# Ternary weights of the down projection quantised behind the last attention tile instead of among the tiles

## The chip, the cores and the metric

One Trainium2 chip; the program runs on its 8 cores, each with one sequence of the batch (512 positions, width 256) and all the weights. The metric is device time in microseconds of the slowest core. Engine names are those of the profile: PE is TensorE (PEld its weight loads), DVE is VectorE, ACT is ScalarE, POOL is GpSimd, SP is the queue of SyncE that issues most DMAs.

## The reference, cut

What is computed for each sequence is an attention layer with a residual and then a gated feed-forward with a residual. The weights of the feed-forward are quantised to three values first, in groups of 64 neighbouring elements:

```python
def ternary_quant(w_fp32, g=64):
    w = w_fp32.astype(jnp.bfloat16)
    w_g = w.reshape(-1, g)
    scale = jnp.clip(jnp.mean(jnp.abs(w_g), axis=-1, keepdims=True), 1e-08, None)
    q = jnp.clip(jnp.round(w_g / scale), -1, 1)
    w_hat = (q * scale).reshape(w.shape)
    return w + jax.lax.stop_gradient(w_hat - w)

x = x + attention(layernorm(x), wq, wk, wv, wo, rel_pos)     # 32 heads of 8, relative bias
x = x + ffn(layernorm(x), ternary_quant(w_gate_up), ternary_quant(w_proj))
#   ffn: gate, up = split(x @ w_gate_up.T); h = silu(gate) * up; rms_norm(h) @ w_proj.T
```

## The kernel before, in words

**Attention.** The 32 heads go in 16 pairs `u`. Each pair has 8 score tiles (128 queries x 512 keys, 4 query blocks for each of two heads). For each tile TensorE makes the scores (L864, letter T), and VectorE adds the bias and takes the row maximum (L774); three PSUM banks take the tiles in turn. When a pair's 8 maxima are there, GpSimd splits them into three bf16 parts (`split_max`, L736 to L739), TensorE transposes them (L871, letter M), ScalarE copies them, and a DMA puts them into rows of `q_op`. Then the transposed scores, already shifted by their maxima, are made anew (L886, letter S) with the near part of the bias (L896, letter N), ScalarE takes the exponential (L815), and TensorE multiplies with the values (L917, letter V), per group of two pairs.

**Quantisation.** The weights come in 12 chunks `b` of 128 x 512: chunks 0 to 7 (`GU_STEPS`) are gate and up, chunks 8 to 11 the down projection. One chunk takes: Abs and Sign on ScalarE (`magnitudes`, L267 and L268); the group sums, 4 matmuls with blocks of ones, on TensorE (`group_sums`, L273, letter Q), which take one turn of the three score banks; the scale on VectorE (`scales`, L281); the comparison |w| > scale/2 on VectorE (`over_half`, L286), which reads scale and |w|, both in SBUF; and on GpSimd four elementwise products or sums of 128 x 512 (`difference`, L291 and L292, then `signed`, L296 and L297), each linked to the one before by a semaphore.

**What sets the order.** TensorE's order is written by hand as letters: `OPENING` once, then `ROUND` over and over, each letter taking the next item of its kind (`tensor_order`, L75). `ROUND` has 16 T and two Q. ScalarE walks the same list. VectorE does the tiles in order; ahead of a tile it does the scale of the sum that was placed there (`SUM_AT`) and, three tiles on, the comparison (`OVER_AT`). `MAGS_AT` (L72) puts `magnitudes` of chunk b ahead of tile 3 of pair 2 + b. GpSimd does `split_max(u)` and then all of a chunk whose sum lies in pair u; the loads of the raw weights are issued from its queue. The last chunk's sum lies ahead of tile 5 of pair 14.

**Behind the last tile.** VectorE goes on with `earlier_groups` (L1057): the reciprocals of the softmax sums of the first six groups, two instructions (L1061), and their products (L1062), each with both operands in SBUF. It then normalises the seventh and the last group (`normalise`, L1070 and L1071), whose results TensorE transposes back (L1214) before the output projection (`project`, L1227). For each of four row tiles t: `moments(t)` on VectorE, `layer_root(t)` on GpSimd (L1028), `norm(t)` on VectorE (a scaling L1100, a cast L1104, a subtraction L1105 with both operands in SBUF), the transposes (L1242) and ScalarE's copy. Matmuls on zeros (`fill`, L1235) stand between them.

**Feed-forward.** 16 steps n, in two halves of 256 columns: `gate_up(n)` (L1255), Silu on ScalarE (L1171), `hidden(n)` on VectorE (L1114), `down(n - 1)` (L1268). The squares (L1182) go to GpSimd, which adds them up (L1044, L1047) for the mean square. TensorE waits for all 12 chunks (`hat_ready`, L1288) ahead of everything behind the attention. VectorE's order at its start is `moments` 0, 1, `norm` 0, 1, `moments` 2, 3, `hidden(0)`, `norm(2)`, `hidden(1)`, `norm(3)`, `hidden(2)` (L1130 to L1143).

Of the kernel before, what the change touches and what calls it, by code (L numbers as in the profile page):

```python
# [12 lines left out]
P = 128  # L13
# [16 lines left out]
PARTS = 3  # L30
# [31 lines left out]
           "STFNTFTFSTFTFNTFMSTFNTFTFSTFTFNTF"  # L62
           "STFQNTFMSTFNTTSTNVTSTNVTQSTMNVTSTNVTSTNTSTNTQSTNTMSTNTSTNVTSTNVT")

ROUND = "STNVTTMSNQSTTNVTSNTTSNTSMNTSTQVNTTSTNVTT"

OVER_AFTER = 3


RAW_AFTER = {0: 0, 1: 1, 3: 2, 5: 3, 7: 4, 9: 5}  # L70

MAGS_AT = {(2 + b, 3): b for b in range(STEPS)}  # L72


def tensor_order():  # L75

    order, done = [], {letter: 0 for letter in "TSNVMQFvp"}

    def last(letter):
        return {"T": NP * UNIT, "S": T * NP, "N": T * NP, "V": NG * T, "M": NP, "Q": STEPS}.get(letter, NP * UNIT)  # L80

    def place_in_order(letter):
        n = done[letter]
        if n == last(letter) or letter == "M" and done["T"] < UNIT * (n + 1):
            return
# [12 lines left out]
    return order  # L98
# [5 lines left out]
TILES_AHEAD = {b: sum(turn[0] == "tile" for turn in TURNS[:TURN_OF["sum", b, 0]]) for b in range(STEPS)}  # L104

SUM_AT = {divmod(n, UNIT): b for b, n in TILES_AHEAD.items()}

# [3 lines left out]
def bank_of(*turn):  # L111
    return TURN_OF[turn] % SCORE_BANKS
# [30 lines left out]
def build(nc, x, wqk_t, wv_t, wo_t, rel_x, w_gu, w_p, fixed, out):  # L143
    with ExitStack() as ctx:
# [94 lines left out]
def quantisation(nc, d, sb, sem):  # L239


    ps, w_raw = d["ps"], d["w_raw"]
    w_abs = sb("w_abs", [P, MAG_BUFS, WB], BF16)
    w_sgn = sb("w_sgn", [P, MAG_BUFS, WB], BF16)
    w_scale = sb("w_scale", [P, 2, WB], BF16)
    w_over = sb("w_over", [P, 2, WB], BF16)
    w_dif = sb("w_dif", [P, WB], BF16)
    signs_ready = sem("signs_ready")
# [3 lines left out]
    hat_ready = d["hat_ready"] = sem("hat_ready")  # L252

    def result(b):

        if b < GU_STEPS:
            block = WB * (b // RAW_STEPS)
            return d["w_guT"][:, b % RAW_STEPS, block:block + WB]
        first = (b - GU_STEPS) * WB // D
        return d["w_pT"][:, first:first + WB // D, :].rearrange("p j o -> p (j o)")  # L260

    def magnitudes(act, b):
        act.wait_ge(d["raw_in"][b // RAW_STEPS], 16)

        if b >= MAG_BUFS:
            act.wait_ge(hat_ready, b - MAG_BUFS + 1)
        nc.scalar.activation(w_abs[:, b % MAG_BUFS], w_raw[:, b], ACT.Abs).then_inc(signs_ready, 1)  # L267
        nc.scalar.activation(w_sgn[:, b % MAG_BUFS], w_raw[:, b], ACT.Sign).then_inc(signs_ready, 1)  # L268

    def group_sums(pe, b, bank):  # L270
        pe.wait_ge(signs_ready, 2 * b + 1)
        for c in range(0, P, STRIP):
            last = nc.tensor.matmul(ps[c:c + STRIP, bank, :], d["grp_ones"][:, c:c + STRIP], w_abs[:, b % MAG_BUFS],  # L273
                                    start=True, stop=True, skip_group_check=True)
        last.then_inc(sums_done, 1)

    def scales(dve, b, bank):
        dve.wait_ge(sums_done, b + 1)
        if b >= 2:
            dve.wait_ge(hat_ready, b - 1)  # L280
        nc.vector.tensor_scalar(w_scale[:, b % 2], ps[:, bank, :], 1.0 / QG, 1e-8, ALU.mult, ALU.max  # L281
                                ).then_inc(scale_ready, 1)

    def over_half(dve, b):
        dve.wait_ge(scale_ready, b + 1)
        nc.vector.scalar_tensor_tensor(out=w_over[:, b % 2], in0=w_scale[:, b % 2], scalar=0.5 + 2.0 ** -9,  # L286
                                       in1=w_abs[:, b % MAG_BUFS], op0=ALU.mult, op1=ALU.is_lt).then_inc(over_ready, 1)

    def difference(chain, b):
        chain.eng.wait_ge(over_ready, b + 1)  # L290
        chain.link(nc.gpsimd.tensor_tensor(w_dif[:], w_scale[:, b % 2], w_abs[:, b % MAG_BUFS], ALU.subtract))  # L291
        chain.link(nc.gpsimd.tensor_tensor(w_dif[:], w_abs[:, b % MAG_BUFS], w_dif[:], ALU.add))  # L292

    def signed(chain, b):
        chain.eng.wait_ge(signs_ready, 2 * b + 2)
        chain.link(nc.gpsimd.tensor_tensor(w_dif[:], w_dif[:], w_over[:, b % 2], ALU.mult))  # L296
        nc.gpsimd.tensor_tensor(result(b), w_dif[:], w_sgn[:, b % MAG_BUFS], ALU.mult).then_inc(hat_ready, 1)  # L297

    return {"magnitudes": magnitudes, "group_sums": group_sums, "scales": scales, "over_half": over_half,
            "difference": difference, "signed": signed}  # L300


def project_qkv(nc, d, sb, sem, x, wqk_t, wv_t, wo_t, rel_x, w_gu, w_p, fixed):
# [348 lines left out]
def attention(nc, d, sb, sem, out, quantise):  # L652
# [75 lines left out]
    def gpsimd(pool, chain):  # L728
# [220 lines left out]
def feed_forward(nc, d, sb, sem, out, w_guT, w_pT, cT, sums_T, probs, ctx_in, ctx_sb, last_ctx):  # L949
# [75 lines left out]
    def gpsimd(pool, chain):  # L1025
# [39 lines left out]
    def vector(dve, chain):  # L1065
# [131 lines left out]
    def tensor(pe):  # L1197
# [175 lines left out]
```

## Time and profile before

| | |
|---|---|
| median of 3 runs | 188.95 us (188.57 to 189.25) |
| the profiled execution | 188.84 us |
| its slowest core | span 187.1 us (8 cores: 184.9 to 187.1) |
| PE busy | 175.2 us (94%) |
| DVE busy | 142.7 us (76%) |
| ACT busy | 108.8 us (58%) |
| POOL busy | 105.9 us (57%) |
| chain that ended last | PE 69%, DVE 14%, issue 5%, ACT 4%, DMA 4% |

The span runs from the first to the last instruction of a core; the execution's own time is 1.7 us more. The shares are averages over stages: about 0 to 70 us projections and the opening of the attention, 70 to 133 us the steady rounds, 133 to 150 us the last pairs and the output projection, 150 to 184 us the feed-forward. In a timeline a line is one instruction or a run of like ones: start, length, engine, line of the kernel, operation, destination and sources, and, in brackets, idle time before it and what ended it. Matmuls that follow each other overlap in the timeline; the chain gives what each adds. All times of rows are from the slowest core, core 3.

### The profile page before, as it was taken

To read this page: it belongs to the slowest core of one execution; us is meant where nothing else is said; L and a number is where in the kernel's file an instruction comes from. 1 tells how busy PE (TensorE), PEld (TensorE's weight loads), DVE (VectorE), ACT (ScalarE), POOL (GpSimd) and SP (SyncE) were. 2 spreads that over 40 slices of the span, in tenths; PEclk is the share of its full clock that TensorE was granted. 3 is DMA by queue.
4 is the path that set the end of the run, shared out by engine and by line. 5 is a ranking of instruction groups with operands and counts; after the bars stand their busy time and mean duration, and the time that the engine had idled before them with its cause. 6 is when DMAs were issued, how large, how long until landed. Compare 5 with 4: busy or idle time off the path is not lost.

```text
span 187.1 us, 5562 instructions; the slowest of 8 cores (184.9 to 187.1 us)
## 1 busy us (share of the span) xinstructions
PE 175.2 (94%) x2193; PEld 91.2 (49%) x2193; DVE 142.7 (76%) x384; ACT 108.8 (58%) x169; POOL 105.9 (57%) x175
## 2 busy tenths in 40 slices
PE   2989999999999999999999999999989999999992
PEld 1754533232445344444444434444433658888881
DVE  1847985888999999999999999999991597123212
ACT  2125213254759869979979799667788134542430
POOL 5630654162358979989899998889400124433341
PEclk9999999999999999999999999999999999999997
DMA  5759433706462331724425343001000000001001
GB/s 122 222 19 160 131 102 109 212 29 176 155 201 71 118 95 31 208 87 103 145 94 153 113 127 121 30 7 66 26 4 0 0 4 0 0 0 60 0 2 56
DMA packets 9099, 15.70 MB, mean 84 GB/s; under 512 B 1544, under 2 KB 5937, under 8 KB 9073
## 3 DMA queue, kind: packets, MB, share of 16 engines
q1 hardware_dynamic: 7697, 11.63, 23.1%
q0 software_dynamic: 944, 3.41, 5.9%
q8 instruction: 17, 0.28, 0.7%
q10 hardware_dynamic: 432, 0.30, 0.7%
q14 instruction: 9, 0.07, 0.1%
HBM read 10.72 MB, written 3.67 MB: 77 GB/s over the span
## 4 chain that ended last, share of the span: by engine, by line
PE 69%; DVE 14%; issue 5%; ACT 4%; DMA 4%; POOL 2%; POOLq 0%; DVEq 0%; ACTq 0%
PE ps L886 11%; PE ps L864 11%; DVE ps L774 9%; PE ps L917 9%; PE ps L1255 7%; PE ps L1268 7%; PE ps L896 4%; PE ps L617 3%; DMA q_op<-max_rows 2%; PE ps L642 2%; ACT probs L815 2%; PE ps L924 2%; PE ps L1227 2%; PE ps L273 2%; PE ps L871 1%
## 5 line engine op out<-in xcount | busy, mean ns | idle before, releaser
L774 DVE CUSTOM_DVE_ANT_0 ps<-ps,toep 128x512 f32<-128x512 f32 x128 | 85.4, 718 | 5.3 <-PE ps L864 4.1
L815 ACT ACTIVATE probs<-ps 128x1024 f32<-128x1024 f32 x64 | 64.9, 1025 | 21.8 <-PE ps L896 21.1
L864 PE MATMUL ps<-k_op,q_op 72*32 72x512 bf16 x480 | 44.0, 381 | 0.2
L886 PE MATMUL ps<-q_op,k_op 123*32 123x512 bf16 x512 | 39.8, 380 | 1.2 <-ACT probs L815 0.7
L917 PE MATMUL ps<-probs,v_st 128*16 128x512 f32 x256 | 33.2, 592 | 0.0
L864 PEld LDWEIGHTS ps<-k_op,q_op 72*32 72x32 bf16 x480 | 12.8, 94 | 22.6 <-DVE row_max L774 11.8
L896 PEld LDWEIGHTS ps<-near_t,hot 96*32 96x32 bf16 x512 | 14.3, 96 | 13.4 <-issue 5.0
L896 PE MATMUL ps<-near_t,hot 96*32 96x160 bf16 (+2 forms) x512 | 20.6, 228 | 0.0
L886 PEld LDWEIGHTS ps<-q_op,k_op 123*32 123x32 bf16 x512 | 13.2, 96 | 13.7 <-issue 4.7
L1114 DVE TENSOR_TENSOR probs<-probs,ps 128x256 f32<-128x256 f32 x16 | 6.7, 420 | 15.3 <-PE ps L1255 13.7
L774 DVE DVE_READ_ACCUMULATOR2_ANT row_max<- 128x1 f32 x128 | 18.3, 143 | 0.0
L1268 PE MATMUL ps<-w_pT,probs 128*128 128x256 f32 x64 | 16.7, 383 | 0.0
L1255 PE MATMUL ps<-xnT,w_guT 128*128 128x256 f16 x128 | 16.4, 273 | 0.0
L1047 POOL TENSOR_TENSOR probs<-probs 128x256 f32<-128x256 f32 x12 | 8.7, 725 | 13.1 <-ACT probs L1182 13.1
L736 POOL CAST max_parts<-row_max 128x8 bf16<-128x8 f32 x16 | 5.4, 337 | 17.9 <-DVE row_max L774 17.8
L1171 ACT ACTIVATE probs<-ps 128x256 f32<-128x256 f32 x16 | 6.2, 385 | 15.5 <-PE ps L1255 15.5
L292 POOL TENSOR_TENSOR w_dif<-w_abs,w_dif 128x512 bf16<-128x512 bf16 x12 | 13.9, 1158 | 0.9
L296 POOL TENSOR_TENSOR w_dif<-w_dif,w_over 128x512 bf16<-128x512 bf16 x12 | 13.9, 1158 | 0.9
L1255 PEld LDWEIGHTS ps<-xnT,w_guT 128*128 128x128 bf16 x128 | 12.4, 98 | 3.5 <-ACT xnT L1164 0.5
L291 POOL TENSOR_TENSOR w_dif<-w_scale,w_abs 128x512 bf16<-128x512 bf16 x12 | 13.9, 1156 | 0.0
L1028 POOL TENSOR_TENSOR rstd<-var_eps,consts 128x1 f32<-128x1 f32 x4 | 2.5, 629 | 19.1 <-DVE var_eps L1093 19.1
L1268 PEld LDWEIGHTS ps<-w_pT,probs 128*128 128x128 f32 x64 | 10.9, 190 | 1.0
(129 smaller groups left out, 241.3 us busy)
## 6 DMA issues: line engine op xcount, KB each, us to landing
q_op<-parts_scr SPq DMA_DIRECT2D x8, 288.0 KB
k_op<-parts_scr SPq DMA_DIRECT2D x24, 96.0 KB
w_raw<-in_w_gu POOLq DMA_DIRECT2D x4, 512.0 KB, 5.9
parts_scr<-split SPq DMA_DIRECT2D x12, 128.0 KB, 3.0
ctx_scr<-ctx_sb SPq DMA_DIRECT2D x6, 256.0 KB, 4.0
w_raw<-in_w_p POOLq DMA_DIRECT2D x2, 512.0 KB, 6.4
wqk<-in_wqk_t SPq DMA_DIRECT2D x2, 384.0 KB, 6.5
x_sb<-in_x SPq DMA_DIRECT2D x2, 256.0 KB, 4.1
```

The lines of the kernel that those rows point to most:

```text
L291: chain.link(nc.gpsimd.tensor_tensor(w_dif[:], w_scale[:, b % 2], w_abs[:, b % MAG_BUFS], ALU.subtract))
L292: chain.link(nc.gpsimd.tensor_tensor(w_dif[:], w_abs[:, b % MAG_BUFS], w_dif[:], ALU.add))
L296: chain.link(nc.gpsimd.tensor_tensor(w_dif[:], w_dif[:], w_over[:, b % 2], ALU.mult))
L774: nc.vector.tensor_tensor_reduce(out=ps[:, bank, :], in0=ps[:, bank, :], in1=toep[:, P * qt:P * qt + S][:, ::-1], scale=1.0, scalar=-3.0e3 ...
L815: nc.scalar.activation(probs[:, T * pair + kt], ps[:, bank:bank + 2, :], ACT.Exp).then_inc(exp_done, 1)
L864: last = nc.tensor.matmul(ps[c:c + STRIP, bank_of("tile", u, i), :], q_op[0:QK_ROWS, head, P * qt + c:P * qt + c + STRIP], k_op[0:QK_ROWS, ...
L886: last = nc.tensor.matmul(ps[c:c + STRIP, shift_bank(u, kt) + s, :], k_op[0:ALL_ROWS, head, P * kt + c:P * kt + c + STRIP], q_op[0:ALL_ROW ...
L896: last = nc.tensor.matmul(ps[32 * j:32 * j + 32, shift_bank(u, kt) + s, lo:hi], hot[:], near_t[:, off:off + hi - lo], start=False, stop=Tr ...
L917: last = nc.tensor.matmul(ps[32 * h:32 * h + VW, CTX_BANK, :], v_st[:, kt, GH * g + h, :], probs[:, T * (h // 2) + kt, h % 2, :], start=(k ...
L1047: nc.gpsimd.tensor_tensor(sq_sum, sq_sum, squares[n % 2], ALU.add).then_inc(sq_added, 1)
L1255: last = nc.tensor.matmul(ps[:, banks[n % 2], 0:HALF_S], w_guT[:, i % C, first:first + P], x_T[:, i, cols], start=(i == 0), stop=(i == 2 * ...
L1268: last = nc.tensor.matmul(ps[:, DOWN[half][v], 0:D], hidden_T[n % 3][:, P * v:P * v + P], w_pT[:, j, :], start=(j == 0), stop=(j == NF - 1 ...
```

## The change

`ROUND` loses its second Q, so one sum stands in each round, and chunks 0 to 7 (gate and up) spread over the places that twelve had. The four sums of the down projection (`LATE`, chunks 8 to 11) are taken only when all 16 maximum transposes are placed: there each leftover T of the round becomes a Q. They come behind near 14,1 (sum 8), behind shifted 14,2 (9 and 10) and behind values 6,3 (11). VectorE does the four scales behind the last tile, then the comparisons of chunks 8 and 9, then `earlier_groups`; the comparisons of 10 and 11 stand in the feed-forward, ahead of `hidden(0)` and of `hidden(1)`. On GpSimd `difference` waits for the scale alone and `signed` for the comparison; behind the last `split_max` it does all of 8 and 9 and the difference of 10, the difference of 11 between `layer_root` 1 and 2, and signed 10 and 11 behind `layer_root(3)`. The late chunks have buffers of their own, in `rest` and `split`, which hold query and key parts early on. TensorE waits for chunks 0 to 7 behind the attention, and for one of chunks 8 to 11 ahead of each second `down` of the first half. `magnitudes` of the chunks are spread up to pair 14.

```diff
-ROUND = "STNVTTMSNQSTTNVTSNTTSNTSMNTSTQVNTTSTNVTT"
+ROUND = "STNVTTMSNQSTTNVTSNTTSNTSMNTSTVNTTSTNVTT"
...
-MAGS_AT = {(2 + b, 3): b for b in range(STEPS)}
+MAGS_AT = {at: b for b, at in enumerate(((2, 3), (3, 3), (4, 3), (5, 3), (7, 3), (8, 3), (10, 3), (11, 3),
+                                         (12, 3), (13, 3), (13, 6), (14, 3)))}
+
+LATE = range(GU_STEPS, STEPS)
...
     def place_in_order(letter):
+        tiles_over = done["M"] == NP
+        if letter == "T" and tiles_over:
+            letter = "Q"
+        elif letter == "Q" and done["Q"] in LATE and not tiles_over:
+            return
...
+    def magnitude(b):
+        return rest[:, b - GU_STEPS, 0:WB // 2].bitcast(BF16) if b in LATE else w_abs[:, b % MAG_BUFS]
...
+    def over(b):
+        return split[:, b - GU_STEPS, 1, :] if b in LATE else w_over[:, b % 2]
...
     def scales(dve, b, bank):
         dve.wait_ge(sums_done, b + 1)
-        if b >= 2:
+        if b in LATE:
+            dve.wait_ge(d["parts_out"][b - GU_STEPS], 16 * PARTS)
+        elif b >= 2:
             dve.wait_ge(hat_ready, b - 1)
...
     def difference(chain, b):
+        chain.eng.wait_ge(scale_ready, b + 1)
+        chain.link(nc.gpsimd.tensor_tensor(rounded(b), scale(b), magnitude(b), ALU.subtract))
+        chain.link(nc.gpsimd.tensor_tensor(rounded(b), magnitude(b), rounded(b), ALU.add))
+
+    def signed(chain, b):
         chain.eng.wait_ge(over_ready, b + 1)
-        chain.link(nc.gpsimd.tensor_tensor(w_dif[:], w_scale[:, b % 2], w_abs[:, b % MAG_BUFS], ALU.subtract))
-        chain.link(nc.gpsimd.tensor_tensor(w_dif[:], w_abs[:, b % MAG_BUFS], w_dif[:], ALU.add))
...
+        for b in LATE[:2]:
+            quantise["difference"](chain, b)
+            quantise["signed"](chain, b)
+        quantise["difference"](chain, LATE[2])
         ff["gpsimd"](pool, chain)
...
         for u in range(NP):
             maxima(u)
+        for b in LATE:
+            quantise["scales"](dve, b, bank_of("sum", b, 0))
+        for b in LATE[:2]:
+            quantise["over_half"](dve, b)
         ff["earlier_groups"](dve, chain)
...
-        for t in range(T):
-            layer_root(t)
+        layer_root(0)
+        layer_root(1)
+        d["difference"](chain, LATE[3])
+        layer_root(2)
+        layer_root(3)
+        d["signed"](chain, LATE[2])
+        d["signed"](chain, LATE[3])
...
         moments(3)
+        d["over_half"](dve, LATE[2])
         hidden(0)
         norm(2)
+        d["over_half"](dve, LATE[3])
         hidden(1)
...
+            if half == 0 and j % 2 == 0:
+                pe.wait_ge(d["hat_ready"], LATE[j // 2] + 1)
...
-        pe.wait_ge(d["hat_ready"], STEPS)
+        pe.wait_ge(d["scale_ready"], STEPS)
+        pe.wait_ge(d["hat_ready"], GU_STEPS)
```

## Rows read from the trace of the kernel before

**Rows 1.** The cores: span and granted TensorE clock, the profiled core.

```profile
core 3: 187.1 us, clock 0.993
```

**Rows 2.** TensorE's timeline in the loop: start us, us, instruction, idle before.

```profile
109.05 0.23 PE L871 MATMUL ps<-id_neg,max_parts 128*24 128x128 bf16 x1 [0.25 <-DVE row_max L774]
...
122.07 0.23 PE L871 MATMUL ps<-id_neg,max_parts 128*24 128x128 bf16 x1 [0.25 <-DVE row_max L774]
```

**Rows 3.** The chain of waits in one round: start us, us, what.

```profile
109.28 0.43 PE ps L886 x8
109.71 0.14 PE ps L896 x8
...
115.75 0.22 PE ps L864 x4
115.96 0.22 PE ps L273 x4
116.18 0.86 PE ps L917 x8
```

**Rows 4.** VectorE's timeline in the same round.

```profile
118.72 0.73 DVE L774 CUSTOM_DVE_ANT_0 ps<-ps,toep 128x512 f32<-128x512 f32 x1
...
119.36 0.69 DVE L286 SCALAR_TENSOR_TENSOR w_over<-w_scale,w_abs 128x512 bf16<-128x512 bf16 x1
119.97 0.69 DVE L774 CUSTOM_DVE_ANT_0 ps<-ps,toep 128x512 f32<-128x512 f32 x1
```

**Rows 5.** VectorE's timeline behind the last tile and in the feed-forward.

```profile
132.17 3.35 DVE L1061 RECIPROCAL sums_T<-sums_T 128x512 f32<-128x512 f32 x1
...
139.53 0.68 DVE L1062 TENSOR_TENSOR cT<-cT,sums_T 64x512 f32<-64x512 f32 x1
144.09 0.26 DVE L1070 RECIPROCAL over_last<-ps 128x16 f32<-128x16 f32 x1 [3.87 <-PE ps L1200]
...
149.97 0.29 DVE L1104 CAST x_hl<-ys 128x256 f16<-128x256 f32 x1
150.30 0.43 DVE L1105 TENSOR_TENSOR x_hl<-ys,x_hl 128x256 f16<-128x256 f32 x1
...
155.70 0.41 DVE L1114 TENSOR_TENSOR probs<-probs,ps 128x256 f32<-128x256 f32 x1
...
157.15 0.41 DVE L1114 TENSOR_TENSOR probs<-probs,ps 128x256 f32<-128x256 f32 x1
```

**Rows 6.** GpSimd's timeline, at five places.

```profile
26.43 0.53 POOL L738 CAST max_parts<-max_rest 128x8 bf16<-128x8 f32 x1
...
60.99 0.19 POOL L738 CAST max_parts<-max_rest 128x8 bf16<-128x8 f32 x1
...
63.89 1.16 POOL L296 TENSOR_TENSOR w_dif<-w_dif,w_over 128x512 bf16<-128x512 bf16 x1
...
148.50 0.58 POOL L1028 TENSOR_TENSOR rstd<-var_eps,consts 128x1 f32<-128x1 f32 x1 [15.12 <-DVE var_eps L1093]
149.70 0.67 POOL L1028 TENSOR_TENSOR rstd<-var_eps,consts 128x1 f32<-128x1 f32 x1 [0.62 <-DVE var_eps L1093]
```

**Rows 7.** TensorE's timeline behind the last tile and in the feed-forward.

```profile
133.53 0.22 PE L871 MATMUL ps<-id_neg,max_parts 128*24 128x128 bf16 x1
...
145.23 0.64 PE L1214 MATMUL ps<-id,c_last 128*64 128x128 f32 x4
...
156.60 1.03 PE L1268 MATMUL ps<-w_pT,probs 128*128 128x256 f32 x4
...
158.56 1.08 PE L1268 MATMUL ps<-w_pT,probs 128*128 128x256 f32 x4
```

**Rows 8.** VectorE's timeline where it meets GpSimd.

```profile
26.22 0.69 DVE L569 COPY k_op<-key_row 64x2048 bf16<-64x2048 bf16 x1
...
64.05 1.54 DVE L286 SCALAR_TENSOR_TENSOR w_over<-w_scale,w_abs 128x512 bf16<-128x512 bf16 x1
```

**Rows 9.** Windows: length, busy us of PE, PEld, DVE, ACT, POOL, then granted clock.

```profile
183.50:185.00 1.50, 0.00 (x0) 0.00 (x0) 0.88 (x2) 0.00 (x0) 0.41 (x1) 0.85 0.00 0
```

More of the change, by code:

```diff
@@ L103 @@
 TURN_OF = {turn: n for n, turn in enumerate(TURNS)}
-TILES_AHEAD = {b: sum(turn[0] == "tile" for turn in TURNS[:TURN_OF["sum", b, 0]]) for b in range(STEPS)}
+TILES_AHEAD = {b: sum(turn[0] == "tile" for turn in TURNS[:TURN_OF["sum", b, 0]]) for b in range(GU_STEPS)}
 SUM_AT = {divmod(n, UNIT): b for b, n in TILES_AHEAD.items()}
@@ L184, in build @@
         quantise = quantisation(nc, d, sb, sem)
+        for name in ("difference", "signed", "over_half"):
+            d[name] = quantise[name]
         projections = project_qkv(nc, d, sb, sem, x, wqk_t, wv_t, wo_t, rel_x, w_gu, w_p, fixed)
@@ L247, in quantisation @@
     w_dif = sb("w_dif", [P, WB], BF16)
+    rest = d["rest"] = sb("rest", [P, 4, S])
+    split = d["split"] = sb("split", [P, 4, PARTS, S], BF16)
     signs_ready = sem("signs_ready")
@@ L252, in quantisation, with sign, scale, rounded @@
     hat_ready = d["hat_ready"] = sem("hat_ready")
+    def magnitude(b):
+        return rest[:, b - GU_STEPS, 0:WB // 2].bitcast(BF16) if b in LATE else w_abs[:, b % MAG_BUFS]
+    def sign(b):
+        return rest[:, b - GU_STEPS, WB // 2:WB].bitcast(BF16) if b in LATE else w_sgn[:, b % MAG_BUFS]
+    def scale(b):
+        return split[:, b - GU_STEPS, 0, :] if b in LATE else w_scale[:, b % 2]
+    def over(b):
+        return split[:, b - GU_STEPS, 1, :] if b in LATE else w_over[:, b % 2]
+    def rounded(b):
+        return split[:, b - GU_STEPS, 2, :] if b in LATE else w_dif[:]
     def result(b):
@@ L263, in magnitudes @@
         act.wait_ge(d["raw_in"][b // RAW_STEPS], 16)
-        if b >= MAG_BUFS:
+        if b in LATE:
+            act.wait_ge(d["parts_ready"], b - GU_STEPS + 1)
+        elif b >= MAG_BUFS:
             act.wait_ge(hat_ready, b - MAG_BUFS + 1)
-        nc.scalar.activation(w_abs[:, b % MAG_BUFS], w_raw[:, b], ACT.Abs).then_inc(signs_ready, 1)
-        nc.scalar.activation(w_sgn[:, b % MAG_BUFS], w_raw[:, b], ACT.Sign).then_inc(signs_ready, 1)
+        nc.scalar.activation(magnitude(b), w_raw[:, b], ACT.Abs).then_inc(signs_ready, 1)
+        nc.scalar.activation(sign(b), w_raw[:, b], ACT.Sign).then_inc(signs_ready, 1)
     def group_sums(pe, b, bank):
@@ L272, in group_sums @@
         for c in range(0, P, STRIP):
-            last = nc.tensor.matmul(ps[c:c + STRIP, bank, :], d["grp_ones"][:, c:c + STRIP], w_abs[:, b % MAG_BUFS],
+            last = nc.tensor.matmul(ps[c:c + STRIP, bank, :], d["grp_ones"][:, c:c + STRIP], magnitude(b),
                                     start=True, stop=True, skip_group_check=True)
@@ L278, in scales @@
         dve.wait_ge(sums_done, b + 1)
-        if b >= 2:
+        if b in LATE:
+            dve.wait_ge(d["parts_out"][b - GU_STEPS], 16 * PARTS)
+        elif b >= 2:
             dve.wait_ge(hat_ready, b - 1)
-        nc.vector.tensor_scalar(w_scale[:, b % 2], ps[:, bank, :], 1.0 / QG, 1e-8, ALU.mult, ALU.max
+        nc.vector.tensor_scalar(scale(b), ps[:, bank, :], 1.0 / QG, 1e-8, ALU.mult, ALU.max
                                 ).then_inc(scale_ready, 1)
@@ L285, in over_half @@
         dve.wait_ge(scale_ready, b + 1)
-        nc.vector.scalar_tensor_tensor(out=w_over[:, b % 2], in0=w_scale[:, b % 2], scalar=0.5 + 2.0 ** -9,
-                                       in1=w_abs[:, b % MAG_BUFS], op0=ALU.mult, op1=ALU.is_lt).then_inc(over_ready, 1)
+        nc.vector.scalar_tensor_tensor(out=over(b), in0=scale(b), scalar=0.5 + 2.0 ** -9,
+                                       in1=magnitude(b), op0=ALU.mult, op1=ALU.is_lt).then_inc(over_ready, 1)
     def difference(chain, b):
+        chain.eng.wait_ge(scale_ready, b + 1)
+        chain.link(nc.gpsimd.tensor_tensor(rounded(b), scale(b), magnitude(b), ALU.subtract))
+        chain.link(nc.gpsimd.tensor_tensor(rounded(b), magnitude(b), rounded(b), ALU.add))
+    def signed(chain, b):
         chain.eng.wait_ge(over_ready, b + 1)
-        chain.link(nc.gpsimd.tensor_tensor(w_dif[:], w_scale[:, b % 2], w_abs[:, b % MAG_BUFS], ALU.subtract))
-        chain.link(nc.gpsimd.tensor_tensor(w_dif[:], w_abs[:, b % MAG_BUFS], w_dif[:], ALU.add))
-    def signed(chain, b):
         chain.eng.wait_ge(signs_ready, 2 * b + 2)
-        chain.link(nc.gpsimd.tensor_tensor(w_dif[:], w_dif[:], w_over[:, b % 2], ALU.mult))
-        nc.gpsimd.tensor_tensor(result(b), w_dif[:], w_sgn[:, b % MAG_BUFS], ALU.mult).then_inc(hat_ready, 1)
+        chain.link(nc.gpsimd.tensor_tensor(rounded(b), rounded(b), over(b), ALU.mult))
+        nc.gpsimd.tensor_tensor(result(b), rounded(b), sign(b), ALU.mult).then_inc(hat_ready, 1)
     return {"magnitudes": magnitudes, "group_sums": group_sums, "scales": scales, "over_half": over_half,
@@ L309, in project_qkv @@
     xnT = d["xnT"]
-    rest = sb("rest", [P, 4, S])
-    split = sb("split", [P, 4, PARTS, S], BF16)
+    rest, split = d["rest"], d["split"]
     stats = sb("stats", [P, T, 6])
@@ L745, in gpsimd @@
                 d["low_parts"](chain, u + 1)
-            for b in range(STEPS):
+            for b in range(GU_STEPS):
                 if sum_u[b] == u:
                     quantise["difference"](chain, b)
-                if sum_u[b] == u:
                     quantise["signed"](chain, b)
```

## The prediction, made before the change was run

> **What bounds the kernel now.** I read the cores first: the profiled core is the slowest, and its span [rows 1] belongs to a run of 188.84 us, 0.1 us under the median of 188.95 us. The sum below is made against 188.84 and holds for the median as well. A measurement of this kernel can tell about 0.3% (0.6 us) from no change.
>
> Next the order on TensorE. From about 70 to 122 us the kernel repeats one round of 16 score tiles and two group sums. The reader is to see in [rows 2] that the same maximum transpose comes again 13.02 us later. The chain of waits [rows 3] prices a round's TensorE work: 16 tiles at 0.22, 8 shifted products at 0.43, 8 near products at 0.14, 4 value steps at 0.86, two transposes and two group sums at about 0.22 each, 12.4 us. VectorE's work per round, from its timeline [rows 4], is 16 tiles at 0.64 and two comparisons at 0.61 from start to next start, and two scales, taken alike: 12.7 us. So both engines are nearly full: VectorE is the tighter one, TensorE is 0.6 us behind it.
>
> After the last tile the engines part. VectorE starts the reciprocals of the earlier groups at 132.17, is through with their product at 140.2, and next works at 144.09 [rows 5]: 3.9 us of slack. GpSimd does nothing for 15 us before root 0 at 148.50 [rows 6]. From 153 us TensorE is the bound.
>
> **The loop loses four steps.** Round by round, four times, one group sum (4 matmuls), one scale and one comparison go away, and on GpSimd four products of 1.16. VectorE would save 2 x 0.61 = 1.2 us a round, TensorE only 0.22. After that TensorE, with 12.2 us, is the fuller one, so a round can't fall below that: 0.8 saved. Going through a round with one sum, two short waits stay (a tile whose bank is not yet free, a product that waits for an exponential), which leaves 12.25 to 12.3. I take 0.75 a round, **-3.0 us**. Bounds: 0.22 a round if VectorE's time is not what sets it (-0.9), 1.2 if TensorE's work overlaps more than the chain shows (-4.8). The moved Abs and Sign of ScalarE cost nothing: it waits for TensorE's near products before many of its exponentials, and the moved pair fills such a wait; without it a shifted product two steps on would be late. No DMA is added, and the six weight loads keep their places on GpSimd's queue.
>
> **The tail.** The maximum transpose of the last pair starts at 133.53 [rows 7]; that time stays, relative to the loop's end. The sums stand behind it: sum 8 behind 14,1 and its near product, ends at 134.6, sum 9 at 135.2, sum 10 at 135.45, sum 11, behind a value step, at 136.7. They lie in TensorE's queue ahead of the near product and the shifted product that ScalarE waits for: 4 x 0.22 = 0.9 at most, some of it under the exponentials, so +0.6 for the exponentials and for what follows them.
> VectorE's scales wait for these sums: 134.65, 135.3, 135.95, 136.75. Then come two comparisons (137.4) and only then the reciprocals, which are queued behind. Without any conflict they would start at 138.65 instead of 132.17, 6.5 us later, which is more than the slack: the block ends at 146.65.
> Now GpSimd works at the same time. The trace has such a meeting: GpSimd's product runs from 63.89 to 65.05 [rows 6], VectorE's comparison, which reads two SBUF operands, is issued at 64.05 and takes 1.54 [rows 8], where it else takes 0.69 [rows 4]. It waited for the product to end. In the other order, VectorE's copies [rows 8] hold up GpSimd's small cast: 0.53 where the one at 61 us takes 0.19 [rows 6]. The Trainium skill, SBUF — State Buffer, section Who interferes with whom, states it as a rule: a VectorE instruction with two SBUF inputs, or in a two-port mode, and a GpSimd instruction that reads SBUF exclude each other for the whole instruction; it speaks against this change, and both rows agree with it.
> GpSimd's queue from the first scale on: difference 8 at 135.4 and 136.6, then signed 8, and so on, ten products at 1.24 a piece, without a pause until 150. So the first comparison waits until 137.8, and the two products of the reciprocals (0.69, two SBUF operands) wait 0.3 and 0.2. The block ends at 147.6. Normalising the seventh group and the last group's first half takes 1.0 from there (it began at 144.09, and TensorE's back transpose, at 145.23, did not wait for it), so that the back transpose now waits until 148.6: **+3.4 us** for everything behind (0.6 of it already in the exponentials). Bounds: +0.6 if the block were hidden, +2.5 without meetings, +7.1 if each of the four meets a whole GpSimd product.
>
> **The entry to the feed-forward.** Root 1 starts at 149.70 and takes 0.67 [rows 6]; the product queued behind it, difference 11, follows right behind, two instructions of 1.16. VectorE is then in norm 0 and norm 1: a scaling, a cast (0.29 for 256 columns, where other 256-column instructions take 0.41 to 0.43: it goes at twice the rate, as the copies of [rows 8], 2048 columns in 0.69, do at a still higher one) and a subtraction with two SBUF operands (0.43) [rows 5]. Times in the old frame: the product starts at 150.75, when norm 0's subtraction ends; norm 1's cast, due 151.09, waits until 151.9; GpSimd's second instruction goes ahead of the subtraction, until 153.35. Norm 1 ends at 153.8 instead of 151.85, and the transposes and gate_up 0 wait for it directly: **+1.9 us**. Bounds: 0 if nothing meets, +2.3 for two whole waits.
>
> **The first hidden tiles.** Comparisons 10 and 11 add 0.6 each to VectorE's queue, ahead of hidden 0 and of hidden 1. Signed 10 and 11 are four GpSimd products. Before, down 2 starts at 158.56 with its first weights in use from 158.72, 1.15 after hidden 2 ended at 157.57, and down 1 starts 0.5 to 0.65 after hidden 1 [rows 5, 7]. In norm 2 the cast waits 0.65 for the first product and the subtraction 1.1 for the second; comparison 11 finds GpSimd waiting for it and runs free; in norm 3 again 0.45 and 1.15. So hidden 2 is late by 1.2 (comparisons) + 1.75 + 1.6 = 4.6, less the 1.15 of slack, and a little for what was rounded away: **+3.6 us** at down 2. From there TensorE sets the pace as before. Bounds: +0.5 without meetings (hidden 1 is then late by 1.14 against a slack of 0.64), +4.7 with four whole waits. The squares' sums, queued behind signed 11, start when square 2 has long to wait in the old times, but all of the feed-forward is later too; cost nothing, and 0.9 on ScalarE alone if the feed-forward were not late. The down projection's waits for the results cost nothing: result 8 is there by 141, 9 by 146, 10 and 11 before down 4.
>
> Sum: 188.84 - 3.0 + 3.4 + 1.9 + 3.6 = **194.7 us**.
>
> **Rivals.**
> (a) The cast does not exclude GpSimd, only instructions with two SBUF operands do. For it: at 149.97 a cast ran its 0.29 [rows 5] while root 1, from 149.70 to 150.37, was going [rows 6]. Against it: that root is a one-column instruction, and the copies did collide. Then norm 1 costs 0.45, the hidden tiles 1.9, and the tail stays: 188.84 - 3.0 + 3.4 + 0.45 + 1.9 = 191.6.
> (b) TensorE's clock falls in the hole. Between 183.5 and 185.0 no matmul runs, and the granted clock averages 0.85 of the upper level, 2.4 GHz [rows 9]: it fell to 1.2 GHz about 1.05 us into that stretch. The change makes a hole of 2.7 us ahead of the back transpose (145.9 to 148.6), and two shorter ones. The 2.7 us of projections and fills behind it would take twice as long, less 1.6 which VectorE needs anyway; with something of that kind at down 1, +2: 196.7. Against it: it must fall on the slowest core.
> (c) Meetings cost only GpSimd, which has time, because VectorE's instruction goes first wherever both are ready. Then VectorE's waits are gone: tail +2.5, entry 0, hidden +0.5, and with -3.0 it comes out at 188.8, no change.
> (d) Faster. As (c), and the round falls to TensorE's pure work and a little under it, 0.95 a round, since its idle pieces go too: -3.8 against +3.0, 188.0. It decides from 0.75 a round on. For it: TensorE waits for VectorE in every round [rows 2, 3]. Against it: [rows 8] shows VectorE waiting 0.85 for GpSimd.
> That the change does not take the four steps out of the loop is excluded by the order itself: sums 8 to 11 come behind the last tile.
>
> **How the numbers follow.** Forecast 0.43, (a) 0.17, (b) 0.17, (c) 0.09, (d) 0.14. The likeliest case alone has 192.7 to 196.3, from half a wait more or less at each meeting and 0.5 to 1 us in the loop. The range must go from (c) to (b): leaving out (d) and the far ends, 188.7 to 197.0. Faster is (d), 0.14; same is most of (c), 0.08; slower the rest, 0.78.
>
> **What would show it.** Rounds of 12.3 us between the same maximum transposes; the first reciprocal 6.5 to 7 us behind the last tile; comparisons and products on VectorE of 1 us and more in the tail, casts at 0.7 to 1.1 and subtractions at 1.5 in norms 1 to 3; the back transpose released by VectorE; TensorE idle ahead of down 1 and down 2. Wrong if the casts and subtractions keep 0.29 and 0.43, or if rounds come down below 12 us, or if the projections behind the hole run at their old 0.22 and the feed-forward starts on time.

## The result, and the profile of the changed kernel

The changed kernel takes 195.25 us (median of 4 runs, 194.75 to 198.65) where the kernel before takes 189.1 us beside it; the ratio is 1.033, 95% interval 1.028 to 1.037. It is slower. The profiled execution took 194.75 us, with a span of 193.0 us on its slowest core, core 5. Some executions of either kernel (above, the one of 198.65 us) are slowed by several us on some of the cores; all ratios, and the times of the experiments, which are medians, leave them out. The argument rests on lengths inside the profiles, which repeat to 0.1 us, those to the end of the span to 0.3.

Cores start the steady rounds up to 2 us apart, so stretches are measured from the last maximum transpose (133.53 in [rows 7], 130.68 here). From it, in us:

| stretch | before | after, core 4 | after, core 5 |
|---|---|---|---|
| rounds of pairs 5 to 15, up to that transpose | 63.74 (core 3) | 61.72 | 61.64 |
| to the first back transpose | 11.70 | 14.40 | 14.41 |
| from there to the next back transpose | 2.22 | 2.21 | 3.15 |
| to gate_up 0 | 19.57 | 23.87 | 24.39 |
| to down 2 | 25.03 | 33.04 | 33.57 |
| to the end of the span | 53.57 | 61.82 | 62.32 |

Cores of the changed kernel, which answer to [rows 1] (span, granted clock):

```profile
core 4: 192.7 us, clock 0.999
core 5: 193.0 us, clock 0.984
```

TensorE's timeline of core 5, in the loop and behind it; it answers to [rows 2, 7]:

```profile
106.71 0.23 PE L909 MATMUL ps<-id_neg,max_parts 128*24 128x128 bf16 x1
...
112.22 0.22 PE L909 MATMUL ps<-id_neg,max_parts 128*24 128x128 bf16 x1
...
119.21 0.23 PE L909 MATMUL ps<-id_neg,max_parts 128*24 128x128 bf16 x1
...
130.68 0.22 PE L909 MATMUL ps<-id_neg,max_parts 128*24 128x128 bf16 x1
...
145.09 0.62 PE L1259 MATMUL ps<-id,c_last 128*64 128x128 f32 x4 [2.11 <-DVE c_last L1114]
145.64 2.67 PE L1272 MATMUL ps<-wo,cT 128*128 128x256 f32 x6
...
161.10 1.13 PE L1315 MATMUL ps<-w_pT,probs 128*128 128x256 f32 x4 [1.77 <-DVE probs L1157]
...
164.25 1.13 PE L1315 MATMUL ps<-w_pT,probs 128*128 128x256 f32 x4 [0.92 <-DVE probs L1157]
```

The same transpose comes again after 12.50 us instead of 13.02. The back transpose, which waited for nobody before, is now released by VectorE, and so are downs 1 and 2. From 145.64 the projections run slow; the windows (columns as in [rows 9]) and the same stretch of core 4 show why:

```profile
143.00:145.00 2.00, 0.00 (x0) 0.00 (x0) 1.90 (x7) 0.00 (x0) 2.00 (x2) 1.00 0.00 0
145.00:148.50 3.50, 3.41 (x11) 2.15 (x12) 1.22 (x5) 0.37 (x1) 1.24 (x2) 0.65 0.00 0
```

```profile
145.28 0.62 PE L1259 MATMUL ps<-id,c_last 128*64 128x128 f32 x4 [2.10 <-DVE c_last L1114]
145.84 1.72 PE L1272 MATMUL ps<-wo,cT 128*128 128x256 f32 x6
```

In 143 to 145 no matmul runs. Behind that pause the clock is at the lower of its two levels, 1.2 GHz, for most of the next 3.5 us (mean 0.65), and six projections take 2.67 us; on core 4, with the same pause, it stays at 2.4 GHz and they take 1.72. It fell on seven of the eight cores.

VectorE's timeline of core 5, which answers to [rows 5]:

```profile
131.75 2.78 DVE L312 TENSOR_SCALAR split<-ps 128x512 bf16<-128x512 f32 x4 [2.29 <-PE ps L302]
134.44 1.63 DVE L317 SCALAR_TENSOR_TENSOR split<-split,rest 128x512 bf16<-128x512 bf16 x2
135.99 3.34 DVE L1104 RECIPROCAL sums_T<-sums_T 128x512 f32<-128x512 f32 x1
139.36 0.69 DVE L1105 TENSOR_TENSOR cT<-cT,sums_T 128x512 f32<-128x512 f32 x1
139.97 3.33 DVE L1104 RECIPROCAL sums_T<-sums_T 64x512 f32<-64x512 f32 x1
143.34 0.73 DVE L1105 TENSOR_TENSOR cT<-cT,sums_T 64x512 f32<-64x512 f32 x1
...
151.00 1.25 DVE L1143 TENSOR_SCALAR ys<-probs,mean_var,rstd 128x256 f32<-128x256 f32 x1
152.29 1.19 DVE L1147 CAST x_hl<-ys 128x256 f16<-128x256 f32 x1
153.51 0.43 DVE L1148 TENSOR_TENSOR x_hl<-ys,x_hl 128x256 f16<-128x256 f32 x1
...
156.85 0.41 DVE L1157 TENSOR_TENSOR probs<-probs,ps 128x256 f32<-128x256 f32 x1
...
157.62 1.13 DVE L1147 CAST x_hl<-ys 128x256 f16<-128x256 f32 x1
158.79 1.33 DVE L1148 TENSOR_TENSOR x_hl<-ys,x_hl 128x256 f16<-128x256 f32 x1
...
160.97 1.13 DVE L1143 TENSOR_SCALAR ys<-probs,mean_var,rstd 128x256 f32<-128x256 f32 x1
162.13 1.20 DVE L1147 CAST x_hl<-ys 128x256 f16<-128x256 f32 x1
...
163.78 0.74 DVE L1157 TENSOR_TENSOR probs<-probs,ps 128x256 f32<-128x256 f32 x2
```

GpSimd's timeline of core 5, which answers to [rows 6]:

```profile
110.72 0.53 POOL L767 CAST max_parts<-row_max 128x8 bf16<-128x8 f32 x1 [4.60 <-DVE row_max L808]
...
139.52 1.55 POOL L323 TENSOR_TENSOR split<-rest,split 128x512 bf16<-128x512 bf16 x1
...
143.49 1.60 POOL L322 TENSOR_TENSOR split<-split,rest 128x512 bf16<-128x512 bf16 x1
...
150.69 1.41 POOL L322 TENSOR_TENSOR split<-split,rest 128x512 bf16<-128x512 bf16 x1
152.18 1.15 POOL L323 TENSOR_TENSOR split<-rest,split 128x512 bf16<-128x512 bf16 x1
```

The scales, comparisons and reciprocals now form one block from 131.75 to 144.0. In it VectorE's products keep 0.69 and 0.73; GpSimd's product beside each stretches from 1.16 to 1.55 and 1.60, so there GpSimd pays. Only the two comparisons are longer, 1.63 instead of 1.3: the first waits some 0.3 for a product. In the norms VectorE pays: the product of 150.69 ends at 152.10, and VectorE's scaling, issued at 151.00, ends at 152.25; the cast behind it waits for the next product, until 153.3. The Trainium skill, SBUF — State Buffer, section Who interferes with whom, has the exclusion and adds that whoever issues first keeps the ports while the other blocks. The two timelines agree, and their order in time tells who pays.

The last rows are the first and the third hidden tile (`hidden(0)` and `hidden(2)`): 6.93 us from start to start, on all eight cores 6.92 or 6.93. In the kernel before it was 2.90, on core 3 from the row below to the 157.15 of [rows 5]:

```profile
154.25 0.42 DVE L1114 TENSOR_TENSOR probs<-probs,ps 128x256 f32<-128x256 f32 x1
```

### The profile page after: what moved, and what is told of

Its sections match the earlier page's. It is cut to its first block and busy times, and to the rows that moved or that the text cites. A ratio compares the mean times of both kernels' runs of the same rounds, so it can differ in the third digit from the quotient of the medians.

```text
span 193.0 us, 5567 instructions; the slowest of 8 cores (192.4 to 193.0 us)
## 1 busy us (share of the span) xinstructions
PE 176.7 (92%) x2193; PEld 92.2 (48%) x2193; DVE 149.1 (77%) x384; ACT 108.8 (56%) x169; POOL 107.2 (56%) x175
## 5 line engine op out<-in xcount | busy, mean ns | idle before, releaser
L1157 DVE TENSOR_TENSOR probs<-probs,ps 128x256 f32<-128x256 f32 x16 | 6.6, 418 | 14.5 <-PE ps L1300 12.1
L1300 PEld LDWEIGHTS ps<-xnT,w_guT 128*128 128x128 bf16 x128 | 12.4, 98 | 3.5 <-ACT xnT L1209 0.5
L962 PE MATMUL ps<-idle 128*128 128x512 bf16 x33 | 10.9, 386 | 0.0
L329 POOL TENSOR_TENSOR w_guT<-w_dif,w_sgn 128x512 bf16<-128x512 bf16 x8 | 9.9, 1244 | 0.6
L522 POOL TENSOR_TENSOR split<-rest,split 128x512 bf16<-128x512 f32 x4 | 4.6, 1159 | 9.2 <-ACT split L637 9.0
L328 POOL TENSOR_TENSOR w_dif<-w_dif,w_over 128x512 bf16<-128x512 bf16 x8 | 9.3, 1163 | 0.6
```

The lines of the kernel that those rows point to most:

```text
L328: chain.link(nc.gpsimd.tensor_tensor(rounded(b), rounded(b), over(b), ALU.mult))
L329: nc.gpsimd.tensor_tensor(result(b), rounded(b), sign(b), ALU.mult).then_inc(hat_ready, 1)
L962: nc.tensor.matmul(ps[:, CTX_BANK, :], d["idle"][:, 0:P], d["idle"][:], start=True, stop=True)
L1300: last = nc.tensor.matmul(ps[:, banks[n % 2], 0:HALF_S], w_guT[:, i % C, first:first + P], x_T[:, i, cols], start=(i == 0), stop=(i == 2 * ...
```

## The experiments

**e1: the first reciprocal ahead of the late scales.**

```diff
+        ff["earlier_groups"](dve, chain, 0)     # reciprocal of sums_T 0 only
         for b in LATE:
             quantise["scales"](dve, b, bank_of("sum", b, 0))
         for b in LATE[:2]:
             quantise["over_half"](dve, b)
-        ff["earlier_groups"](dve, chain)
+        ff["earlier_groups"](dve, chain, 1)     # the rest
```

> The changed kernel with the first reciprocal of the earlier groups put ahead of the late scales, into the 2.3 us in which VectorE waits for sum 8. My theory (the tail is late because VectorE's block of scales, comparisons and reciprocals stands in a queue behind the sums): the block ends 2.3 us earlier, the back transpose follows by about 2.2, TensorE's hole ahead of it goes and the clock stays up (0.9 more on the cores where it fell), against which root 0 may wait up to 0.7 for GpSimd's ten products, which start 1.0 later: 2.0 to 2.8 us faster than the change, 192.3 to 193.2. Rival, the four sums in TensorE's queue make the tail late: no gain, 195.2, or a loss of up to 1 us because sum 11's bank is released later.

Measured 193.6 us (3 runs), ratio 1.015 (0.999 to 1.031); the changed kernel has 194.75 to 195.51. The back transpose comes 12.89 us behind the last maximum transpose, 1.52 earlier; the clock no longer falls on any core (2.20 us between the back transposes). VectorE's timeline, core 0:

```profile
128.78 3.35 DVE L1108 RECIPROCAL sums_T<-sums_T 128x512 f32<-128x512 f32 x1
132.16 2.48 DVE L312 TENSOR_SCALAR split<-ps 128x512 bf16<-128x512 f32 x4
134.56 1.92 DVE L317 SCALAR_TENSOR_TENSOR split<-split,rest 128x512 bf16<-128x512 bf16 x2
136.40 1.64 DVE L1110 TENSOR_TENSOR cT<-cT,sums_T 128x512 f32<-128x512 f32 x1
```

The reciprocal fills the idle 2.29 us ahead of the scales. The gain, 1.52 where some 2.2 was expected, is smaller than 2.29 because the product that follows now meets GpSimd the other way round (1.64 instead of 0.69). So the block's length is what sets the back transpose, and a meeting changes sides with the order.

**e2: difference 11 ahead of root 0.**

```diff
         quantise["difference"](chain, LATE[2])
+        quantise["difference"](chain, LATE[3])
         ff["gpsimd"](pool, chain)
...
         layer_root(1)
-        d["difference"](chain, LATE[3])
```

> The changed kernel with difference 11 on GpSimd ahead of root 0 instead of between roots 1 and 2. My theory (norm 1 on VectorE waits for these two instructions, 0.84 in its scaling and 0.90 in its cast): norm 1's three instructions take 0.41, 0.29 and 0.43 again, and gate_up 0 comes 1.6 to 1.9 us earlier; root 0 waits at most 0.2 for the two products: 193.4 to 193.7. Rival, the entry is late because of the clock or the fills: no change, 195.2.

Measured 193.56 us (3 runs, 193.50 to 196.12), ratio 1.019 (1.003 to 1.036). On the core whose clock did not fall, core 0, gate_up 0 starts 22.28 us behind the last maximum transpose instead of 23.87: 1.59 us, all of it from norm 1, whose three instructions are back at 0.41, 0.29 and 0.43. On the seven cores whose clock fell it starts at 23.7: with norm 1 out of the way it is the slowed TensorE that is late there, by 1.4.

**e3: as e2, and signed 10 and 11 behind norm 3.**

```diff
-        d["signed"](chain, LATE[2])
-        d["signed"](chain, LATE[3])
         for n in range(N):
+            if n == 2:
+                pool.wait_ge(xs_ready, T)
+                d["signed"](chain, LATE[2])
+            if n == 3:
+                d["signed"](chain, LATE[3])
```

> As the run with difference 11 early, and signed 10 and 11 on GpSimd stand behind norm 3 and between the sums of the squares, so that no GpSimd product runs while VectorE is in a norm. My theory (the first hidden tiles are late by the meetings, 3.3 us beside the two comparisons): all casts and subtractions take 0.29 and 0.43, down 2 comes 1.7 + 3.2 us earlier relative to the last maximum transpose, 190.2 to 190.8. Rival, the two comparisons in VectorE's queue or the wait of down for the late results set it: at most 1 us below the run with difference 11 early.

Measured 190.83 us (1 run), at the upper edge of what was expected; one run gives no verdict. Down 2 starts 29.6 to 29.8 us behind the last maximum transpose on cores 0, 1 and 4 to 7; e2's cores whose clock fell, as it did here, have 31.6 to 32.2. Lengths from gate_up 0 mislead here, since the fallen clock makes gate_up 0 itself late (23.7, where e2's core 0 has 22.28). VectorE's own stretch is the cleaner measure, core 0:

```profile
155.19 0.42 DVE L1160 TENSOR_TENSOR probs<-probs,ps 128x256 f32<-128x256 f32 x1 [0.30 <-PE ps L1303]
155.53 0.41 DVE L1146 TENSOR_SCALAR ys<-probs,mean_var,rstd 128x256 f32<-128x256 f32 x1
155.97 0.29 DVE L1150 CAST x_hl<-ys 128x256 f16<-128x256 f32 x1
156.30 0.43 DVE L1151 TENSOR_TENSOR x_hl<-ys,x_hl 128x256 f16<-128x256 f32 x1
156.64 0.88 DVE L317 SCALAR_TENSOR_TENSOR split<-split,rest 128x512 bf16<-128x512 bf16 x1
...
158.54 0.85 DVE L1151 TENSOR_TENSOR x_hl<-ys,x_hl 128x256 f16<-128x256 f32 x1
159.32 0.41 DVE L1160 TENSOR_TENSOR probs<-probs,ps 128x256 f32<-128x256 f32 x1
```

With GpSimd's products out of the norms, scaling, cast and subtraction of norm 2 are back at 0.41, 0.29 and 0.43 us. From hidden 0 to hidden 2 it is 4.13 us instead of 6.93, so 2.8 of the 4.0 came back though comparison 11 still stands there. Of the 1.2 that is left, 0.6 is that comparison and 0.6 two smaller meetings (0.88 at the comparison, 0.85 in norm 3). The meetings are the larger part there, 3.4 of 4.0.

**e4: nine matmuls on zeros in the hole ahead of the back transpose.**

```diff
+        fill(9, XT)
```

> The changed kernel with nine matmuls on zeros (nothing of the result hangs on them) behind the first step of the output projection, in the hole of 2.1 us ahead of the back transpose; they take 9 x 0.216 = 1.9 us. If the fall of the clock costs what core 5 shows against core 4 (0.93 us between the two back transposes): the clock stays at its upper level between 143 and 155 us on all cores, and the kernel is 0.4 to 0.9 us faster, 194.3 to 194.8. Rival, the half clock is hidden under VectorE's moments and norms: the clock stays up and the time is 195.2, no change.

Measured 194.74 and 197.46 us (2 runs), which give no verdict. All eight cores show 2.20 us between the back transposes and gate_up 0 at 23.87, where the cores of after whose clock fell have 24.0 to 24.7. The span ends 61.6 behind the last maximum transpose, where those cores have 61.8 to 62.6; but core 4 of after, whose clock stayed up, has 61.8 too. The fallen clock thus costs 0.1 to 0.8 us at gate_up 0, and at the end 0.2 to 1.0 against this kernel but 0 to 0.8 against core 4. It is small here because norm 1 is late at the same place; e2 shows 1.4 at gate_up 0 once it is not.

**e5: the late work behind the norms.** The first reciprocal as in e1; comparisons 10 and 11 behind `hidden(2)`; signed 10, difference 11 and signed 11 between the square sums. Nothing is left out, four chunks stay late.

```diff
         hidden(2)
+        d["over_half"](dve, LATE[2])
+        d["over_half"](dve, LATE[3])
```

> All four chunks late, with the first reciprocal ahead of the late scales, comparisons 10 and 11 on VectorE behind hidden 2, and signed 10, difference 11 and signed 11 on GpSimd behind norm 3, between the sums of the squares. My theory: the parts measured one by one add up. From the last maximum transpose to the end of the span 53.6 us before, plus 1.2 at the back transpose, plus 0.2 to 0.4 for root 0, nothing at the entry and at down 2, plus 0.5 to 1.5 at down 6, which waits for chunk 11: 55.5 to 56.7, against which the loop gives 2.1: 188.8 to 190.0, with no fall of the clock before the end. Rival, the comparisons and the products cost the same wherever they stand: 58 or more from the last transpose on, as with the signed products behind the norms, 191 or more.

Measured 190.25 us (7 runs), ratio 1.0064 (1.0026 to 1.0102). The back transpose comes at 12.89, gate_up 0 at 20.74, down 2 at 26.20, the end at 56.5 to 56.7: 5.2 us less than core 4 of after. Down 2 is 1.17 behind that of before, the end 3.0, so some 1.8 is paid later in the feed-forward. TensorE's timeline of core 0 shows most of it: down 6 waits for chunk 11, whose last product on GpSimd ends only then. All eight cores have this wait, 1.55 to 1.77, and the expectation had charged 0.5 to 1.5 for it.

```profile
165.18 1.10 PE L1324 MATMUL ps<-w_pT,probs 128*128 128x256 f32 x4 [1.56 <-POOL w_pT L329]
```

**e6: the same with three late chunks.** Sum 8 goes back into the loop, at a place of the kernel before; only one round has two sums.

```diff
-ROUND = "STNVTTMSNQSTTNVTSNTTSNTSMNTSTVNTTSTNVTT"
+ROUND = "STNVTTMSNQSTTNVTSNTTSNTSMNTSTRVNTTSTNVTT"   # R: a sum in the round of tile 109
-LATE = range(GU_STEPS, STEPS)
+LATE = range(GU_STEPS + 1, STEPS)
```

> As the run with four late chunks, but chunk 8 stays in the loop, so that GpSimd has chunks 9 and 10 and difference 11 done before root 0, and only signed 11 stands behind norm 3. My theory: the loop gives 3 x 0.53 = 1.6 us, the tail takes 0.9 to 1.3 (three sums, one meeting), the rest nothing: 188.3 to 188.8, 0.1 to 0.3% under the kernel before. Rival, the loop gives little as long as one round keeps two sums: 189 or more.

Measured 189.5 us (8 runs), ratio 1.0054 (1.0011 to 1.0096). The round with two sums takes 13.02 us, those with one 12.49 to 12.6. The end comes 54.4 to 54.8 behind the last maximum transpose, 1.0 behind before, against 1.5 to 1.6 saved in the loop. So most cores are some 0.5 us shorter than before: over the 8 runs the median core has a span of 185.6 us, against 186.1. But the slowest core, which is the metric, has 187.8 against 186.9. In the profile two of the eight, core 1 most (190.8), are held up in the loop. TensorE's timeline of that core has the place:

```profile
48.28 1.04 PE L929 MATMUL ps<-q_op,k_op 123*32 123x512 bf16 x8 [3.14 <-DMA q_op<-max_rows]
```

**e7: the comparisons of chunks 4 to 7 left out. e8: their sums cut to one matmul of 32 columns.** The first leaves work out and the second cuts it, so that neither gives the right result; they tell what bounds a round.

```diff
-                if (u, i) in OVER_AT:
+                if (u, i) in OVER_AT and OVER_AT[u, i] < 4:     # e7
...
-        for c in range(0, P, STRIP):
+        for c in range(0, P if cols == WB else STRIP, STRIP):   # e8, cols = 32 for chunks 4 to 7
```

> The changed kernel with the comparisons of chunks 4 to 7 left out (their products use an older chunk's comparison), 0.61 us of VectorE's time in each of the last four rounds. My theory (TensorE bounds the round once the second sum is out): the round between the same maximum transposes stays at 12.5 us, at least 12.4. Rival (VectorE still bounds it, and the loop gave 0.53 of 1.2 for some other reason): 11.9.

> The changed kernel with the sums of chunks 4 to 7 cut from four matmuls of 512 columns to one of 32, so that their scales are not the right ones: 0.2 us less of TensorE's time in each of the last four rounds. My theory (TensorE bounds the round): 12.5 less 0.2, 12.3 us. Rival (VectorE or the exponentials bound it): 12.5.

Rounds of e7: 12.23 us (195.28 us in its one run). Rounds of e8: 12.49, unchanged (196.39). Both contradict the theory that TensorE's work bounds the round: 0.2 us less of TensorE's work gives nothing, 0.61 us less of VectorE's gives 0.26. The timeline of e7, core 0, against the cast of 0.53 at 110.72 above:

```profile
109.90 0.19 POOL L767 CAST max_parts<-row_max 128x8 bf16<-128x8 f32 x1 [4.67 <-DVE row_max L808]
...
111.17 0.22 PE L909 MATMUL ps<-id_neg,max_parts 128*24 128x128 bf16 x1
```

With the comparison there, GpSimd's first step of the maximum split waits 0.34 us for it, and the transpose waits for the split. That made a new theory: it is the place of the comparison that costs the 0.26.

**e9, e10, e11: e6 with `OVER_AFTER` 4, 5 and 2 instead of 3. e12: the kernel before with 4.**

```diff
-OVER_AFTER = 3
+OVER_AFTER = 4
```

> The kernel of e6 with each comparison of the loop four tiles behind its sum's place instead of three: then the even pair's eighth tile is followed by the next pair's first tile and only then by the comparison. Theory (the comparison starts just when GpSimd wants to split the maxima, and the even maximum transpose waits for that split): the first cast of the split is back at 0.19 us instead of 0.53, the transpose comes some 0.3 us earlier, the rounds take 12.2 to 12.3 us instead of 12.49, the loop gives 0.8 to 1 us more than in e6, and the ratio to the kernel before is 1.000 to 1.003. Rival 1 (it was VectorE's own 0.61 us that left with the comparison, wherever it stands): rounds unchanged at 12.49. Rival 2: the comparison meets the next instructions of the split instead, one of which takes 0.5 us: rounds of 12.4 to 12.5.

> The kernel of e6 with each comparison five tiles behind its sum's place. It is issued when the split is over and GpSimd's difference of the same chunk starts. Theory: the split is free (0.19 to 0.20 us an instruction), rounds of 12.2 to 12.3 us as far as the comparison doesn't wait; but if the difference (1.16 us) is first, the comparison waits up to a whole product, VectorE is 0.5 to 1.1 us late with its next tile, and the rounds are 12.3 to 12.7. Rival (VectorE's time counts and not the place): 12.49.

> The kernel of e6 with each comparison two tiles behind its sum's place, ahead of the even pair's eighth tile, when GpSimd stands still. Theory: no meeting, the cast takes 0.19 us, but the eighth maximum itself is 0.61 us later, so the transpose is later than with the meeting (0.34): rounds of 12.5 to 12.8 us. Rival (VectorE's time counts and not the place): 12.49.

> The kernel before, unchanged but for its comparisons, which stand four tiles behind their sums instead of three. In it too the first cast of one split in each round takes 0.53 us beside a comparison. Theory of the place: the meeting goes, and the rounds of 13.02 us get up to 0.3 us shorter, 12.7 to 12.8, ratio 0.994 to 0.997. Rival: VectorE with two comparisons, two scales and 16 tiles (12.7 us) is the bound there, GpSimd works through without a pause so that the comparison now meets a product: 13.0 or longer, ratio 1.000 or more.

| comparison | first or last step of the split | comparison | round of one sum |
|---|---|---|---|
| left out (e7) | 0.19 | | 12.23 |
| 2 tiles on (e11) | 0.19 | 0.69 | 12.41 |
| 3 tiles on (e6) | cast 0.53 | 0.69 | 12.49 |
| 4 tiles on (e9) | last step 0.63 | 0.69 | 12.74 |
| 5 tiles on (e10) | 0.20 | 1.33 | 13.38 |

e9 took 192.7 us, ratio 1.019 (1.013 to 1.025), e10 193.9, 1.026 (1.022 to 1.031), e11 192.59 in its one run, e12 192.0, 1.020 (1.013 to 1.026), with rounds of 13.52 instead of 13.02. GpSimd and VectorE in e9, core 2:

```profile
110.74 0.19 POOL L771 CAST max_parts<-row_max 128x8 bf16<-128x8 f32 x1 [4.78 <-DVE row_max L812]
...
111.43 0.69 DVE L321 SCALAR_TENSOR_TENSOR w_over<-w_scale,w_abs 128x512 bf16<-128x512 bf16 x1
111.55 0.63 POOL L774 TENSOR_TENSOR max_parts<-max_rest,max_parts 128x8 bf16<-128x8 f32 x1
```

The meeting went from the first step of the split to the last, as the second rival had it. Later is worse each time. Without any meeting (e11) the round is only 0.08 shorter than with one at the cast; another 0.18 goes only when the comparison itself goes. So the new theory holds for 0.08 of the 0.26, and the rest is VectorE's own time ahead of the maxima. The place of before is within 0.08 of the best tried for a round with one sum; with two sums, or in the last stretch, 2 is worse than 3 (13.49 against 13.02, 12.1 against 11.46).

e9 also shows that a late core is one with a slow transfer: cores 0, 3 and 7 have waits of 2.83, 1.31 and 2.25 us for the copy of the maxima into `q_op`, and exactly those three have spans of 189.4 and more, where the other five have 186.4 to 187.5. After core 7's wait the granted clock was at 0.66 over the next 5 us. Why that transfer is late on some cores is open. No core of the profiles of before and of after has such a wait; single cores of e1, e4, e8, e10 and e11 have it too (0.9 to 2.9 us). It is in the times of these kernels, so the rounds are the surer measure.

## Why the prediction came out

The time forecast, 194.7 us, is 0.55 below the median measured, and the range held it. Two of its steps were off by 0.7 and 0.9, in opposite directions. By its steps:

- **The loop: mis-sized.** It was to give 3.0 us and gave 2.1 (63.74 to 61.64), 0.53 a round and not 0.75. The failed claim is that TensorE becomes the bound once VectorE is relieved. e7 and e8 contradict it: a smaller sum on TensorE gives nothing, one comparison fewer gives 0.26. VectorE's tiles, and the split behind them, still set the even transpose. The prediction's own sums had TensorE only 0.3 us behind VectorE (12.4 against 12.7), not the 0.6 it wrote.
- **The tail: right mechanism, 2.7 instead of 3.4.** Scales waited for the sums, the reciprocals for the block, the back transpose for VectorE, all as forecast. The seventh group's transposes, which wait for nothing of the block, come 0.55 later (10.41 on core 4 against 9.86, from the last maximum transpose): that is the 0.6 charged for the four sums. What was too large is the price of the meetings: I had VectorE wait 0.5 for GpSimd at the products, and there GpSimd waited; the 0.4 charged at the first comparison was about right (0.3). Rival (c) was right for the products of this stretch alone. e1 confirms that the length of the block sets the time.
- **The entry: 1.6 instead of 1.9.** Place and cause hold (e2 gives 1.59 back). But it was the scaling and the cast that waited (1.25 and 1.19), where I had the cast and the subtraction.
- **The hidden tiles: 3.7, forecast 3.6.** Core 4 is 4.3 us later than before at gate_up 0 and 8.0 at down 2. Here too the scaling of norm 3 paid (1.13), which I had not charged, while the subtraction of norm 3 paid almost nothing. The sum is right, its parts are partly luck: the meetings took 3.4 from hidden 0 to hidden 2, forecast 3.35, in norm 3 on other instructions than named; the comparisons took the 1.2; the slack gave 0.95 instead of 1.15; and the forecast's own terms add up to 3.4, not to the 3.6 it took. e3 removes 2.8 by moving GpSimd's products alone, e5 all of it.
- **The clock, rival (b):** it fell beside the forecast, not instead of it, and cost 0.1 to 0.8 us at gate_up 0 (0.5 on core 5) and at most 1.0 at the end (e4), not 2.
- **Rival (a)** is out: casts took 1.13 to 1.20. **Rival (d)** is out: rounds of 12.5, and VectorE paid in the norms.
- **The signs named:** the first reciprocal came 6.7 us behind the last tile, the back transpose was released by VectorE, and TensorE idled ahead of downs 1 and 2, all as forecast. Rounds of 12.3 and products of 1 us and more on VectorE in the tail did not appear (12.5, and 0.69 and 0.73).

Without a fallen clock the terms give -2.1 + 2.7 + 1.6 + 3.7 = +5.9, and core 4 has +8.25 - 2.1 = +6.15 at its end. The remaining 0.25 lies behind down 2, and the cores of before differ as much there (53.5 to 53.8 at the end). That the total came within 0.6 is in part luck: the loop gave 0.9 less than forecast and the tail took 0.7 less.

Of what the change costs, the arrangement explains most: e5, with the same four chunks late but out of the way of the norms, is at 1.006 and not at 1.033, and e6, with three, at 1.005. No kernel tried beats the one before.

## What to carry to other kernels

Work moved from a full loop into a stretch that looks idle must be costed against each short chain of that stretch: here 15 idle us of GpSimd and 3.9 of VectorE were not room for it, since both engines' operands meet in SBUF and the moved block stood ahead of reciprocals that the end waited for. Move the piece behind the short chain (norms, hidden tiles), not beside it, and look at who issues first at each meeting. Behind it, look at who waits for the result: in e5 the last piece came too late for the product that needs it. Before you name the next bound of a loop, take a little work from each of the two candidates and see which one shortens it.

## What the hardware did that I had not expected

- VectorE's scaling of one SBUF tile by two one-column operands (256 columns, f32) waits for a GpSimd product like the cast: 1.25 and 1.13 us, 0.41 when GpSimd is still. The Trainium skill, SBUF — State Buffer, section Who interferes with whom, lists such scalings among those that can use both ports; here 0.41 is no faster than the 0.41 to 0.43 of other 256-column instructions, and still it waited.
- A one-column root on GpSimd (0.58 to 0.67 us) next to a cast cost the cast nothing, 0.29 us.
- After a pause of 2.1 us on TensorE the clock fell on seven of eight cores and not on the eighth; with the same pause it fell on three in e7 and on all eight in e8.
- A transfer of 6 KB that is ready in time on most cores held TensorE for 1.3 to 3.1 us on single cores of e6 and e9, three of eight in e9.
